# Storing the split q and k once, head pairs side by side, and expanding them on the load

**Trace summary.** The page is one execution under the profiler, slowest core; times in us unless marked ns, Lnnn a source line. Parts: engine busy times, 40 slices in busy tenths (PEclk is TensorE's granted clock), DMA queues, the critical chain, the costliest instruction groups (busy, mean ns, idle before and its releaser), DMA issues.

```text
span 709.5 us, 18732 instructions
## 1 busy us (share of the span) xinstructions
PE 620.1 (87%) x6430; PEld 358.4 (51%) x6430; DVE 560.8 (79%) x1722; ACT 482.7 (68%) x1110; POOL 445.7 (63%) x813
## 2 busy tenths in 40 slices
PE   3478799999999999999999999999998279999992
PEld 2344554555554554455545544544443147677772
DVE  7566699999999999899999998989962106776775
ACT  2226568888888888888888888887887244444530
POOL 5513234668787787787877877666666603445455
PEclk9657899999999999999999999999999579999997
DMA  5785989868658747676477466664311023333411
GB/s 114 157 208 150 230 213 228 224 167 159 163 121 200 177 106 207 163 147 161 123 164 183 100 161 173 120 159 92 67 36 26 30 61 87 102 106 97 122 56 37
DMA packets 143959, 95.70 MB, mean 135 GB/s; under 512 B 11884, under 2 KB 139717, under 8 KB 143864
## 3 DMA queue, kind: packets, MB, share of 16 engines
q1 hardware_dynamic: 138728, 85.82, 51.3%
q0 software_dynamic: 4096, 7.81, 3.6%
q10 hardware_dynamic: 1040, 0.87, 0.5%
HBM read 47.70 MB, written 45.74 MB: 132 GB/s over the span
## 4 chain that ended last, share of the span: by engine, by line
PE 68%; ACT 12%; DMA 6%; DVE 5%; issue 5%; SPq 2%; POOL 2%; another core or an unknown queue 0%; ACTq 0%; POOLq 0%; DVEq 0%
PE ps_b L586 15%; PE ps_o L613 15%; ACT prob L850 8%; PE ps_a L1504 8%; PE ps_b L1498 4%; PE ps_a L568 4%; PE ps_f L527 3%; PE ps_m L631 2%; PE ps_a L1498 2%; PE ps_f L517 2%; PE ps_f L1498 2%; DVE mx L1056 2%; DMA out<-o 2%; PE ps_m L659 2%; DMA stack<-part 2%
## 5 line engine op out<-in xcount | busy, mean ns | idle before, releaser
L1056 DVE TENSOR_REDUCE mx<-ps_a 128x2 f32<-128x512 f32 (+1 forms) x576 | 358.7, 651 | 48.9 <-PE ps_a L568 47.0
L850 ACT ACTIVATE prob<-ps_b 128x512 f32<-128x512 f32 (+1 forms) x576 | 302.9, 586 | 66.0 <-PE ps_b L586 64.6
L586 PE MATMUL ps_b<-qs,ks 59*128 59x256 bf16 (+1 forms) x1152 | 187.7, 269 | 23.8 <-ACT prob L850 14.6
L568 PE MATMUL ps_a<-ks,qs 56*128 56x256 bf16 (+1 forms) x1152 | 186.0, 272 | 10.8 <-DMA ks<-stack 6.5
L613 PE MATMUL ps_o<-prob,vp 128*32 128x256 f32 (+1 forms) x2304 | 152.5, 376 | 0.0
L586 PEld LDWEIGHTS ps_b<-qs,ks 59*128 59x128 bf16 x1152 | 76.7, 95 | 118.5 <-ACT prob L850 64.0
L1648 POOL DMA_INDIRECT out<-res,dest x64 | 62.3, 974 | 78.5 <-DVE res L1621 62.6
L1351 POOL DMA_INDIRECT routed<-row,slot x64 | 67.1, 1049 | 34.7 <-issue 31.3
L613 PEld LDWEIGHTS ps_o<-prob,vp 128*32 128x32 f32 x2304 | 57.8, 109 | 52.6 <-issue 32.0
L568 PEld LDWEIGHTS ps_a<-ks,qs 56*128 56x128 bf16 x1152 | 74.3, 96 | 19.4 <-DVE mx L1056 8.0
L1504 PE MATMUL ps_a<-w_sb,prob 128*128 128x128 f32 x512 | 59.7, 275 | 2.1 <-ACT prob L1556 2.1
(11 more groups left out here) (155 smaller groups left out, 1023.8 us busy)
## 6 DMA issues: line engine op xcount, KB each, us to landing
stack<-part SPq DMA_DIRECT2D x36, 384.0 KB, 3.6
qs<-stack SPq DMA_DIRECT2D x72, 192.0 KB
ks<-stack SPq DMA_DIRECT2D x72, 192.0 KB
stack<-part SPq DMA_DIRECT2D x36, 256.0 KB, 3.6
stack<-part SPq DMA_DIRECT2D x36, 128.0 KB, 4.5
routed<-empty SPq DMA_DIRECT2D x8, 520.0 KB, 5.0
rows_sb<-routed SPq DMA_DIRECT2D x16, 260.0 KB, 2.9
xt<-x SPq DMA_DIRECT2D x16, 256.0 KB, 2.9
```

Of the source, the lines that this page charges most:

```text
L568: ins = nc.tensor.matmul(ps_a[:, n % 3, qt * S:qt * S + keys.stop - keys.start], qs[half, b, hp, qt * P:(qt + 1) * P], ks[half, b, hp, key ...
L586: ins = nc.tensor.matmul(ps_b[:, 1 - e, kt * n:(kt + 1) * n], ks[half, u % STACKS, hp, kt * P:(kt + 1) * P], qs[half, u % STACKS, hp, quer ...
L850: nc.scalar.activation(prob[:, hp, half * n:(half + 1) * n], ps_b[:, half, 0:n], ACT.Exp).then_inc(exp_done, 1)
L1056: nc.vector.reduce_max(mx[:, u % 2, :, col], ps_a[:, n % 3].rearrange("p (t k) -> p t k", t=2)[:, :, 0:k], axis=AX).then_inc(max_done, 1)
```

**Old kernel.**

- median of 3 runs: 693.2 us (692.97 to 694.75)
- span of the profiled execution, its own time by the page: 709.5 us
- PE busy: 620.1 us, 87%
- DVE, ACT, POOL busy: 79%, 68%, 63%
- mean granted clock of PE: 0.945
- packets of the DMA queues, bytes: 143959, 95.70 MB
- of these under 2 KB: 139717
- chain that ended last: PE 68%, ACT 12%, DMA 6%, DVE 5%, issue 5%

**Task.**

```python
q = (xn @ wq.T + bq) * 8 ** -0.5          # 16 heads of 8 channels
k = xn @ wk.T + bk
s = einsum('bqhd,bkhd->bhqk', q, k)       # scores
a = softmax(s)
o = einsum('bhqk,bkhd->bqhd', a, v) @ w_out.T + b_out
```

**Change tried.** The parts (q's three and k's three) are stored once each: a half of the channels goes out in one transfer as [part, channel of a head, head pair, token], 512 B at a time, two transfers a unit. For a channel the eight head pairs then lie side by side in 4 KB. The load makes the repetition: terms 0 to 2, 3 to 4 and 5 are three groups, and each group of each half is one transfer that fills q's and k's stack together, in rows of 4 KB, six transfers a unit. For that, the channels of q and k come out of the projection in another order, so the columns of the weights and the biases are reordered at the start: q's weights in the scaling that VectorE did already, k's in a copy on ScalarE, the biases in their load.

```diff
+PARTS = 3
+TERM_GROUPS = ((0, 3), (3, 2), (5, 1))
...
             empty=sb("empty", [P, T // P // 8, ROW]))
-        stack = nc.dram_tensor("stack", [U, 2, P, TERMS, S], BF16, kind="Internal").ap()
+        stack = nc.dram_tensor("stack", [U * 2 * 2 * PARTS + 4, DH, NH // 2, S], BF16, kind="Internal").ap()
         x_local = nc.dram_tensor("x_local", [B, LW, D], F32, kind="Internal").ap()
...
     bv_col = sb("bv_col", [P, 2 * D])
+    wqk = sb("wqk", [P, 2, 2, D])
     block_q = sb("block_q", [NBLK, S])
...
-    qs = sb("qs", [P, STACKS, NH // 2, S], BF16)
-    ks = sb("ks", [P, STACKS, NH // 2, S], BF16)
+    stacks = sb("stacks", [P, 2, STACKS, NH // 2, S], BF16)
+    qs, ks = stacks[:, 0], stacks[:, 1]
     vp = sb("vp", [P, VBUF, 2, NH, 32])
...
+    k_ordered = sem("k_ordered")
...
             first = 12 * (p % 2) + 6 * h
-            for t0, n, apart in ((0, 3, 3), (3, 2, 4), (5, 1, 5)):
-                src = part[:, first:first + 2 * apart].rearrange("p (s t) n -> p s t n", s=2)[:, :, 0:n]
-                sp.dma_start(stack[u, :, :, t0:t0 + n, :].rearrange("s c t n -> c s (t n)"),
-                             src.rearrange("p s t n -> p s (t n)")).then_inc(stack_stored[u % 4], 16)
+            for e in range(2):
+                at = 2 * PARTS * (2 * u + e)
+                sp.dma_start(stack[at:at + 2 * PARTS].rearrange("t d g n -> (d g) t n"),
+                             part[HALF * e:HALF * e + HALF, first:first + 2 * PARTS]).then_inc(stack_stored[u % 4], 16)
...
             wait(sp, scores, 16 * (u - STACKS + 1))
-            sp.wait_ge(stack_stored[u % 4], 48 * (u // 4 + 1))
+            sp.wait_ge(stack_stored[u % 4], 32 * (u // 4 + 1))
             if u < STACKS:
...
                                  nomask[:].to_broadcast([NBLK, NH // 2, S])).then_inc(stack_loaded[b], 16)
-            for s, dst in enumerate((qs, ks)):
-                src = stack[u, s].rearrange("(g e d) t n -> e (d t) g n", e=2, d=DH)
+            for t0, n in TERM_GROUPS:
+                apart = 2 * PARTS - n
                 for e in range(2):
-                    sp.dma_start(dst[HALF * e:HALF * e + STACK, b], src[e]).then_inc(stack_loaded[b], 16)
+                    at = 2 * PARTS * (2 * u + e)
+                    src = stack[at:at + 2 * apart].rearrange("(s t) d g n -> s t d (g n)", s=2)[:, 0:n]
+                    row0 = HALF * e + DH * t0
+                    sp.dma_start(stacks[row0:row0 + DH * n, :, b].rearrange("p s g n -> p s (g n)"),
+                                 src.rearrange("s t d x -> (t d) s x")).then_inc(stack_loaded[b], 16)
...
             cols = columns(half)
-            nc.tensor.matmul(banks(0, half)["q"], c["wqkv"][:, kind(0), 0:D], xg[:, cols],
+            nc.tensor.matmul(banks(0, half)["q"], wqk[:, kind(0), 0], xg[:, cols],
                              start=True, stop=True).then_inc(projected_q, 1)
-            nc.tensor.matmul(banks(0, half)["k"], c["wqkv"][:, kind(0), D:2 * D], xg[:, cols],
+            nc.tensor.matmul(banks(0, half)["k"], wqk[:, kind(0), 1], xg[:, cols],
                              start=True, stop=True).then_inc(projected_k, 1)
...
             bank = banks(p)[what]
-            w = c["wqkv"][:, kind(p)]
             if what == "v":
                 for t in (2 * half, 2 * half + 1):
-                    last = nc.tensor.matmul(bank[:, t * D:(t + 1) * D], xg[:, t * P:(t + 1) * P], w[:, 2 * D:3 * D],
+                    last = nc.tensor.matmul(bank[:, t * D:(t + 1) * D], xg[:, t * P:(t + 1) * P], c["wqkv"][:, kind(p), 2 * D:3 * D],
                                             start=True, stop=True)
...
             elif what == "q":
-                last = nc.tensor.matmul(bank[:, half * S:(half + 1) * S], w[:, 0:D], xg[:, half * S:(half + 1) * S],
+                last = nc.tensor.matmul(bank[:, half * S:(half + 1) * S], wqk[:, kind(p), 0], xg[:, half * S:(half + 1) * S],
                                         start=True, stop=True)
...
             else:
-                last = nc.tensor.matmul(bank[:, half * S:(half + 1) * S], w[:, D:2 * D], xg[:, half * S:(half + 1) * S],
+                last = nc.tensor.matmul(bank[:, half * S:(half + 1) * S], wqk[:, kind(p), 1], xg[:, half * S:(half + 1) * S],
                                         start=True, stop=True)
...
                 extra = 0 if u < LU else 32
-                pe.wait_ge(stack_loaded[b], 64 * (u // STACKS + 1) + extra)
+                pe.wait_ge(stack_loaded[b], 96 * (u // STACKS + 1) + extra)
                 if u == 0:
...
+        pe.wait_ge(k_ordered, 1)
...
             act.wait_ge(projected_q, upto(p, 1 if h is None else h))
-            wait(act, stack_stored[(2 * p) % 4], 48 * (p // 2))
-            wait(act, stack_stored[(2 * p + 1) % 4], 48 * (p // 2))
+            wait(act, stack_stored[(2 * p) % 4], 32 * (p // 2))
+            wait(act, stack_stored[(2 * p + 1) % 4], 32 * (p // 2))
             nc.scalar.activation(part_of(p, 0, h), by_unit(banks(p, h)["q"], h), ACT.Identity,
...
         for name, src in needed_first.items():
-            act.dma_start(c[name][:], src).then_inc(first_loaded, 16)
+            if name == "bqk":
+
+                act.dma_start(c[name][:].rearrange("p s k -> p (s k)"),
+                              src.rearrange("(g x) s k -> x g (s k)", g=NH // 2)).then_inc(first_loaded, 16)
+            else:
+                act.dma_start(c[name][:], src).then_inc(first_loaded, 16)
         act.wait_ge(pow_set, 1)
...
         act.wait_ge(first_loaded, 16 * len(needed_first))
+        nc.scalar.copy(wqk[:, :, 1].rearrange("p k (x g) -> p k x g", g=NH // 2),
+                       c["wqkv"][:, :, D:2 * D].rearrange("p k (g x) -> p k x g", g=NH // 2)).then_inc(k_ordered, 1)
         scale_shift(0, 0)
...
         nc.vector.memset(c["powm"][:], -0.5).then_inc(pow_set, 1)
-        nc.vector.memset(ks[:].bitcast(F32), TWO_MINUS_ONES).then_inc(stacks_cleared, 1)
+        nc.vector.memset(ks.bitcast(F32), TWO_MINUS_ONES).then_inc(stacks_cleared, 1)
         nc.vector.memset(nomask[:].bitcast(U32), 0).then_inc(stacks_cleared, 1)
...
         nc.vector.tensor_scalar(bq_scaled[:], c["bqk"][:, :, 0], SCALE, None, ALU.mult)
-        nc.vector.tensor_scalar(c["wqkv"][:, :, 0:D], c["wqkv"][:, :, 0:D], SCALE, None, ALU.mult).then_inc(scaled, 1)
+        nc.vector.tensor_scalar(wqk[:, :, 0].rearrange("p k (x g) -> p k x g", g=NH // 2),
+                                c["wqkv"][:, :, 0:D].rearrange("p k (g x) -> p k x g", g=NH // 2),
+                                SCALE, None, ALU.mult).then_inc(scaled, 1)
         normalize_first(0, (0, 1))
```

**Effect.** Run time went up by 0.9%.

| | time, median | ratio to the kernel before |
|---|---|---|
| kernel before | 693.1 us | |
| changed | 699.7 us (694.6 to 702.2) | 1.009 [1.0061, 1.012] |
| changed, a second time beside the kernel before at 691.9 us | 698.6 us (696.8 to 700.1) | 1.0109 [1.0085, 1.0133] |

The change made the kernel about 1% slower: 6.6 to 6.7 us. The first profile of the kernel before, from which the rows ahead of the prediction come, was of an unusually long execution (a unit took 14.1 us on average in the steady stretch, 13.5 to 13.8 us in the other profiles), so what follows is read against a second profile of it, shown with the first experiment.

The account below looks back on a forecast made before the run. It took the split q and k transfers to bind only where a stack has no work to hide behind: about 2 us off in the opening and 1 us net at 63 to 79 us, in all about 3 us, giving 690.0 us (684.5 to 695.0).

Parts of the forecast that it names:

- The steady units would neither gain nor lose: Steady stretch: PE busy 95.73 of 100 us, DMA engines at 0.63, so halving what is stored buys nothing.
- Unit 0's store, with one issue fewer and half the bytes, would be 1 to 2 us faster: Opening, unit 0's store: one issue of three goes, 384 KB instead of 768 KB, 1 to 2 us off.
- Loads in 4 KB rows would land 1.5 us sooner: Opening, unit 0's loads: 192 rows of 4 KB for 1536 pieces, perhaps 1.5 us off the 4.52 us landing.
- Two more load issues would cost 0.9 us a unit: SP's queue: two more load issues at about 0.47 us each, leaving 0.5 us gained on unit 0's loads.
- At 63 to 79 us the landings would each shrink by about 1 us, 1 us net: SP's path at 63 to 79 us: store's and maxima's landings about 1 us shorter each, loads add 0.9 us.
- The weights' reordering would hide in ACT's idle time: Start, on ACT: the reordering falls into idle time before the first normalised input.
- The strongest way to the other side: SP's queue paces until about 125 us, about 0.5 us more in some seven units: about 697 us; slower overall 0.11.

Follow-up runs that it names:

- the first experiment: The kernel before, run once more unchanged to get a second profile of it: 692.5 us, ratio 1.0015 [0.9987, 1.0043].

**Why the prediction was wrong.**

**Main cause.** The change made the kernel about 1% slower because the loads became uneven and more numerous, and what is issued behind them came late. The change cuts each half's 48 rows into loads of 24, 16 and 8 rows. Each load leaves landing marks, updates of its semaphore as its shares land: 13, 16 and 9 of them (702 a semaphore over the execution, where 16 throughout would give 882). We read that as 12, 16 and 8 DMA engines: one mark of each 24-row load came 0.16 us after the end of its issue, and the others more than a microsecond later. With the terms regrouped as three times 16 rows, and the same bytes, issues and 4 KB rows, the kernel took 694.0 us instead of 698.6 us: ratio to the kernel before 1.0036 [1.002, 1.0052] instead of 1.0109 [1.0085, 1.0133]. So about two thirds of the loss was the spread. From a unit's last load issue to its last landing took 5.2 us before, 6.5 us in the changed kernel and 5.1 us with even loads. If the engines taken are the same low ones each time, the busiest carry 64 KB of a unit's 768 KB where they carried 48 KB: 16 rows of 4 KB against 96 pieces of 512 B. The transfer that ends last is the one that is waited for, so a fall in the mean (DMA share 0.70 to 0.66 between 110 and 262 us) and a rise in the wait go together.

A second pair, in the old layout, points the same way without proving it: with two of the kernel before's loads cut into 32 and 16 rows it took 695.6 us, cut into 40 and 8 rows 697.5 us, with intervals that overlap.

**The rest.** The kernel before with two more load issues a unit, evenly spread, took 695.6 us, ratio 1.0056 [1.0035, 1.0076]. In its trace the row maxima of units 2 to 4 (of 36, counted from 0) stood ready for 7.9 us together before SP's queue came to issue them; in two profiles of the kernel before it was 3.3 and 3.8 us. The changed kernel with even loads is at 1.0036, so its lighter store and fewer store issues gave back at most a part of what the two issues cost; that it gave back anything is not shown, since the intervals overlap.

**Step by step.**

- *The steady units would neither gain nor lose.* Right for PE's pace: it was busy 149.83 us before and 149.84 us after between 110 and 262 us, and 204.23 and 204.22 us between 292 and 500 us. It missed that one spot inside the stretch can lose: at 262 to 292 us SP's queue also loads expert weights, and the changed kernel lost 2.5 us there in one profile and 0.5 us in the other. With even loads nothing was lost there, in the one profile of that kernel.
- *Unit 0's store, with one issue fewer and half the bytes, would be 1 to 2 us faster.* Right in size, in part by luck: it was not the bytes. The loads could be issued at 25.2 to 26.8 us in four profiles with the new store, after 26.6 to 28.2 us in four with the old one. The issue taken away gave 1.1 to 1.4 us of that (the last one at 20.4 us instead of 21.5 to 21.8 us). The landing after it took 4.8 to 6.3 us with the new store and 4.8 to 6.7 us with the old, so a lighter landing is not shown.
- *Loads in 4 KB rows would land 1.5 us sooner.* This is the step that failed. No row stood behind the 1.5 us; fewer packets had been taken for less time. The landing of unit 0's loads, from the last issue, took 6.3 to 6.5 us after 4.5 to 4.8 us, and a unit's loads from first issue to last landing 8.9 us after 6.9 us. Two causes: the uneven spread, and rows that were no cheaper by the byte. A 4 KB packet of these loads took 335 ns on average and 309 ns at the median; a packet of 512 B in the kernel before took 39 and 27 ns, so eight of them 313 and 216 ns. Even loads in 4 KB rows landed in 5.1 us from the last issue, no sooner than the old ones in 5.2 us. The first scores started at 33.5 and 33.9 us, after 33.8 and 34.2 us in the kernel before: nearly all of the store's gain was eaten.
- *Two more load issues would cost 0.9 us a unit.* Too much for the issues alone: unit 0's six took 2.31 us where four took 1.89 us. The 0.84 us that this price was read from covered both issues of a pair, and the six took 0.30 to 0.42 us each, where most of the four took 0.47 us.
- *At 63 to 79 us the landings would each shrink by about 1 us, 1 us net.* Wrong in sign. From ready to landed, the maxima of units 2 to 4 took 18.5 and 18.6 us together, after 15.7 and 15.2 us. PE waited 3.7 us for them between 58 and 112 us after 2.0 us, and 4.9 us after 3.6 us in another pair of profiles. The changed kernel was 1.8 to 2.2 us behind at unit 4, with even loads 0.6 us; two profiles of the kernel before differ by 1.4 us there, so these lags are rough.
- *The weights' reordering would hide in ACT's idle time.* Right: the copy took 0.62 us in a gap of 5 us on ACT.
- *The strongest way to the other side, a pace set by SP's queue through the first units, 697 us.* Near in time and half right in mechanism: the two extra issues cost 0.56% when added alone to the kernel before, and in its profile all of that by unit 4. It also had 4 KB rows land no sooner, which is so with even loads. It left out the spread over the engines, which was the larger part.

**What stays open.** The profiles of the changed kernel were of its faster executions (694.6 and 696.8 us), so they show 2.7 and 4.9 us of the loss, and the rest of the 6.7 us was not seen in a trace. Which engines a short transfer takes is not in the records. How the loss divides between the maxima in the first units and the store of ACT's normed rows later rests on single profiles. Putting the maxima ahead of the loads made the kernel take 955.9 us, with 428.3 us of waiting in SP's queue, and could not tell.

**What to carry to other kernels.**

Count the engines of each transfer, not only its bytes and pieces: a change that cuts packets by a third and bytes by 15% was 1% slower, two thirds of it because groups of 24 and 8 rows did not spread like groups of 16. What a heavier or uneven transfer costs is paid by whatever is issued behind it in the same queue, here the row maxima and a store whose buffer ACT needed; so ask of every transfer who waits for the ones behind it. A queue with slack on average can still have two or three places without any.

**What the runs showed of the hardware that was not expected.**

A 4 KB packet of the loads took as long by the byte as eight of 512 B (335 ns on average against 8 x 39 ns, with other transfers running beside them). Transfers of 40, 24 and 8 rows left 11, 13 and 9 landing marks, one of 16, 32 or 48 rows left 16. The six issues of a unit were shorter when their transfers left fewer marks: 2.5 us for 24, 16 and 8 rows, 2.9 us for three times 16. And a store of 128 KB that was not touched landed 0.9 us later (4.1 us and 4.95 us) when only the cut of the loads ahead of it changed from 32 and 16 rows to 40 and 8.
